# Splitting the LoRA factor a0 ahead of weight unit 2 in an fp32-accurate adapter network

### What is the reference?

```python
def _L0_cond_ref(x, adapter_mapping, W, b, lora_As, lora_Bs):
    SCALING = 2.0
    base_out = jnp.einsum('bti,oi->bto', x, W) + b
    A = lora_As[adapter_mapping]                        # a0: 1024 x 16 per batch element
    Bm = lora_Bs[adapter_mapping]                       # b0: 16 x 1024
    lora_h = jnp.einsum('bti,bir->btr', x, A)
    lora_out = jnp.einsum('btr,bro->bto', lora_h, Bm)
    return base_out + lora_out * SCALING

x = x + _L0_cond_ref(x, ids0, W, b, lora_As, lora_Bs)   # x is 8 x 256 x 1024
x = x + _L1_cond_ref(x, W_gate, W_up, W_down, A_gate, B_gate, A_up, B_up, A_down, B_down, ids1, 0)
#   gate and up: 1024 x 2752 each; silu(gate) * up; down: 2752 x 1024; a LoRA term on each
x = x + _L2_cond_ref(x, A2, B2, ids2)
x = x + _L3_cond_ref(x, A3, B3, ids3)
```

### What was edited?

Each of the two engines takes the a0 factor out of its place behind unit 2 and does it right ahead of unit 2. The instructions, their number and the gather stay as they are, and so does TensorE's list.

```diff
@@ ScalarE @@
             for n in range(len(W_PARTS)):
+                if W_PARTS[n][0] == 2:
+                    a0_hi()
                 first_hi(n)
                 if n == 0:
                     first_x_hi(0)
                 if n + 1 < len(X_PARTS):
                     first_x_hi(n + 1)
-                if W_PARTS[n][0] == 2:
-                    a0_hi()
             b0_hi()
@@ VectorE @@
             for n in range(len(W_PARTS)):
+                if W_PARTS[n][0] == 2:
+                    a0_lo()
                 first_lo(n)
                 if n == 0:
                     first_x_lo(0)
                     find_rows()
                 if n + 1 < len(X_PARTS):
                     first_x_lo(n + 1)
-                if W_PARTS[n][0] == 2:
-                    a0_lo()
             dve.wait_ge(bias_mask_in, 16)
```

### What did one profiled run look like?

One profiled execution on the slowest core, in us unless ns is written; L12 is line 12 of the kernel. 1 busy time (PEld: TensorE's weight loads), 2 busy tenths in 40 slices (PEclk: granted clock), 3 DMA queues, 4 the chain that ended last, 5 costly groups with the idle time before them and its releaser, 6 DMA issues.

```text
span 244.4 us, 3577 instructions; the slowest of 8 cores (241.2 to 244.4 us)
## 1 busy us (share of the span) xinstructions
PE 233.9 (96%) x1400; PEld 207.3 (85%) x1400; DVE 160.0 (65%) x250; ACT 130.0 (53%) x215; POOL 18.9 (8%) x35
## 2 busy tenths in 40 slices
PE   7976999999999999999999999999999999999991
PEld 7955889888888888888888888888988888888980
DVE  1446699779966687657888657866856565565222
ACT  3435564478755567545777547755744443333011
POOL 8500110004300100000300000000000000000000
PEclk9999999999999999999999999999999999999997
DMA  5999767346997475453597553444485554700005
GB/s 88 273 256 305 242 191 210 152 173 194 260 301 279 168 240 188 170 196 91 188 264 261 186 186 117 173 174 172 176 274 174 172 172 178 233 22 0 3 0 172
DMA packets 8624, 44.43 MB, mean 182 GB/s; under 512 B 1088, under 2 KB 1744, under 8 KB 4384
## 3 DMA queue, kind: packets, MB, share of 16 engines
q1 hardware_dynamic: 7344, 40.11, 49.5%
q0 software_dynamic: 1120, 3.84, 6.5%
q10 hardware_dynamic: 144, 0.26, 0.4%
HBM read 43.16 MB, written 1.05 MB: 181 GB/s over the span
## 4 chain that ended last, share of the span: by engine, by line
PE 80%; DVE 9%; DMA 5%; SPq 2%; ACT 2%; issue 1%; ACTq 0%
PE acc L800 75%; DMA raw<-in_weights 5%; PE proj L800 4%; DVE wlo L562 4%; SPq L271 1%; DVE res L660 1%; DVE res L664 1%; DVE x_both L562 1%; ACT whi L357 1%; SPq L267 1%; ACT res L552 0%; ACT rows_hi L357 0%; DVE r_gu L654 0%; DVE r_uv L654 0%; DVE r_up L654 0%
## 5 line engine op out<-in xcount | busy, mean ns | idle before, releaser
L800 PE MATMUL acc<-x_both,whi 128*128 128x512 f32 (+1 forms) x400 | 136.4, 384 | 1.5 <-DVE x_both L562 0.7
L562 DVE TENSOR_TENSOR wlo<-raw,whi 128x1024 fp32r<-128x1024 f32 (+2 forms) x76 | 88.7, 1167 | 32.9 <-ACT whi L357 32.8
L800 PE MATMUL acc<-x_both,wlo 128*128 128x256 f32 x384 | 107.5, 280 | 0.0
L357 ACT ACTIVATE whi<-raw 128x1024 fp32r<-128x1024 f32 (+2 forms) x76 | 76.4, 1007 | 20.9 <-PE acc L800 13.4
L800 PEld LDWEIGHTS acc<-x_both,whi 128*128 128x128 f32 x400 | 73.9, 188 | 15.5 <-DVE wlo L562 1.0
L800 PEld LDWEIGHTS acc<-x_both,wlo 128*128 128x128 f32 x384 | 72.5, 189 | 1.3
L800 PE MATMUL acc<-act_both,whi 128*128 128x512 f32 (+1 forms) x189 | 59.6, 370 | 0.0
L800 PE MATMUL acc<-act_both,wlo 128*128 128x256 f32 x168 | 47.0, 280 | 0.0
L800 PEld LDWEIGHTS acc<-act_both,whi 128*128 128x128 f32 x189 | 34.1, 188 | 5.8
L800 PEld LDWEIGHTS acc<-act_both,wlo 128*128 128x128 f32 x168 | 31.7, 189 | 0.1
L357 ACT ACTIVATE x_both<-res 128x256 fp32r<-128x256 f32 (+2 forms) x20 | 9.2, 460 | 37.4 <-DVE res L677 16.7
(11 more groups left out here) (124 smaller groups left out, 162.5 us busy)
## 6 DMA issues: line engine op xcount, KB each, us to landing
raw<-in_weights SPq DMA_DIRECT2D x33, 1024.0 KB, 6.4
raw<-in_weights SPq DMA_DIRECT2D x4, 512.0 KB, 11.1
out_y<-res SPq DMA_DIRECT2D x3, 256.0 KB, 3.1
raw<-in_weights SPq DMA_DIRECT2D x4, 128.0 KB, 5.0
res<-in_x SPq DMA_DIRECT2D x2, 256.0 KB, 5.9
raw<-in_weights SPq DMA_DIRECT2D x2, 256.0 KB
raw<-in_last_weights SPq DMA_DIRECT2D x1, 512.0 KB, 3.6
res<-in_x SPq DMA_DIRECT2D x1, 384.0 KB
```

The costliest lines, as they stand in the source:

```text
L357: return nc.scalar.activation(dst, src, ACT.Copy, scale=scale)
L562: return nc.vector.tensor_tensor(dst, src, hi.bitcast(F32), ALU.subtract)
L800: return pe.matmul(dst, stationary, moving, start=start, stop=stop)
```

### What were the times without the change?

| what | value |
|---|---|
| measured, three executions | 248.18, 246.89, 245.5 us (median 246.89) |
| the profiled execution | 246.18 us |
| its span, slowest core (core 6) | 244.4 us |
| spans of cores 0 to 7 | 241.2, 243.7, 242.9, 243.4, 243.0, 242.9, 244.4, 244.3 us |
| TensorE (PE) busy, core 6 | 233.9 us, 96% of the span |
| VectorE (DVE) busy | 160.0 us, 65% |
| ScalarE (ACT) busy | 130.0 us, 53% |
| GpSimd (POOL) busy | 18.9 us, 8% |
| mean granted TensorE clock | 0.993 to 0.997 of full speed on all cores |

### What did the forecast say?

TensorE, busy for 96% of the span, was taken to set the time. The slowest core was to fall from 244.4 to about 243.2 us, a sum of -1.0 to -1.3 us, giving 245.8 us, range 244.3 to 247.4.

### Faster or slower?

The edit hardly moved the run time (-0.47%).

The kernel after took 245.26 us (median of 22 executions) beside 246.08 us for the kernel before on the same chips. The ratio after to before is 0.9953, with a 95% interval of 0.9932 to 0.9973, so a gain of about 0.5%. That is 0.8 us by the medians and 246.08 x 0.0047 = 1.2 us by the ratio. The ratio leaves out the executions that ran in a slower state, while the medians take all 22.

What follows compares the result with a forecast made beforehand.

Steps and rivals of the forecast that it cites:

- The main cause: TensorE ahead of the a0 projection, core 6: 2.03 us wait shrinks as VectorE's 1.23 us on unit 2 no longer precedes a0.
- That unit 2 can afford to come second: ScalarE and VectorE, core 6: unit 2 is split by 21.25 us, and the projection ends near 21.4.
- The arrival of the gather: a0's gather on core 6: issued at 8.55 us, takes 9.9, lands near 18.45, 0.55 us behind unit 2.
- the term on core 6: Start of the a0 projection on core 6: 1.2 us earlier, with the factor split near 19.25 instead of 20.4 us.
- a wait that it is spared early is kept to the end: TensorE's list, almost without a gap: an early spared wait stays gained unless another wait takes its place.
- no new wait or one of a tenth: TensorE behind the a0 projection: unit 2 split by 21.25 us, projection ending near 21.4, so at most a tenth waited.
- win back all of its 1.6 us: TensorE's wait for the a0 factor on core 7: costs 1.6 us, all expected back.
- the 0.6 us forecast for this core: Core 1, at 243.7 us: then among the slowest, gains less, about 0.6 us by estimate.

### Why was the prediction right in its sum and missed a step?

The prediction was 245.8 us with a range of 244.3 to 247.4 and a fall of 1.0 to 1.3 us; measured were 245.26 us, a fall of 0.8 us by the medians and a ratio of 0.9953 (0.9932 to 0.9973), that is 1.2 us. Point by point:

**The main cause was named rightly.** The gain comes from a shorter wait of TensorE ahead of its projection on the factor a0, because VectorE no longer makes the low part of weight unit 2 (1.23 us) before the low part of a0. (ScalarE rounds each piece to a high part, and VectorE then makes the low remainder.) That was the forecast. Before, the low part of a0 began 1.27 us after the high part on core 6; after, 0.55 us. The projection began at 20.47 us before and 18.79 after, the wait fell from 2.03 to 1.12 us. The two halves of the change, run alone, show that the gain needs VectorE. With only ScalarE's half the kernel took 248.06 us beside 246.49, ratio 1.0038 (1.0002 to 1.0074): VectorE then let the high part of a0 lie until unit 2 was rounded and subtracted, and the distance grew to 2.65 us. With only VectorE's half it took 245.76 us, ratio 0.9974 (0.9950 to 0.9997), by the ratios about half of the gain, though the interval does not separate it from the whole. ScalarE's move alone brings no gain; with VectorE's it lets a0 start when its own gather lands, not behind unit 2's rounding of 1.06 us. The Trainium skill, page "Perfetto Trace Analysis", section "Optimization Strategies", advises to "optimize those engines that are blocking the critical path to keep the matmul engine going"; these rows agree, since the same 1.23 us of VectorE's work costs TensorE time ahead of a0 and little behind it.

**That unit 2 can afford to come second was right.** The estimate was that unit 2 would be split at about the end of the projection. On core 6 after, unit 2's low part began at 19.39 us and takes 1.23, so it was whole at 20.62, and the projection ended at 20.93. No wait arose there.

**The arrival of the gather was taken as fixed, and it scatters.** The forecast took the landing at 18.45 us of core 6 and had the projection start near 19.25; it started at 18.79, as the gather landed near 17.84. In the profiled execution after, the eight landings lie between about 16.3 and 17.9 us. This made the term on core 6 too small by 0.5 us, which is luck and not the change.

**The step that failed: "a wait that it is spared early is kept to the end", with no new wait or one of a tenth.** Ahead of unit 4, the first weight unit behind the four that come in parts, a wait of 0.61, 0.67, 0.31 and 0.37 us arose on cores 2, 3, 4 and 5. On core 4 it was for that unit's own load. On all others unit 4 starts at the later of two times: 8.0 to 8.1 us after the projection's start, or 6.56 us after ScalarE takes up unit 3, since unit 3, the second factor b0, the rounding of the projected rows and unit 4 follow each other on ScalarE and VectorE. In the kernel before, the second already ruled on cores 0, 2, 4 and 5, so the 0.57 to 0.80 us that TensorE waited for a0 on three of them were worth little or nothing: on core 2 the projection moved from 18.61 to 18.02 us and unit 4 from 26.85 to 26.82. Only cores 1, 3, 6 and 7 were ruled by a0, and not all of them with room for the whole wait. The forecast had core 7 win back all of its 1.6 us; in that trace the second limit stood at 20.57 + 6.56 = 27.13 us against a start of 27.84, so 0.7 us could be kept. By this estimate core 7 would have stayed at about 243.6 us and the kernel would have gained 0.8 us instead of 1.2. The sum came out because the four cores ruled by a0 were also the four slowest (243.4 to 244.4 us), because the slowest core is what is measured, and because the loads landed sooner in the execution after, with unit 3 taken up at 19.30 us on core 7: unit 4's latest start fell from 28.51 to 26.92 us, while the mean over the cores fell by only 0.86. Part of the latter figures is scatter of the arrivals between two executions.

**What the forecast left out: the clock.** It reckoned with waits alone. On core 1 of the kernel before the granted clock was 0.50 to 0.52 (1.2 instead of 2.4 GHz) between 15 and 18 us, after a wait of 1.93 us for x; that is part of why it came to the a0 wait late and stood only 0.64 us, so the 0.6 us forecast for this core was a fair reading. Such falls cost more elsewhere. Over all the executions timed with the experiments, cores with a mean granted clock of at most 0.990 had spans 1.5 us longer than the others with the kernel before. There were 31 of 240 of them with that kernel, 25 of 88 with only ScalarE's half, 4 of 96 with only VectorE's half. Without them ScalarE's half still costs 0.7 us (243.54 against 242.82 us, mean over the cores), so the main cause stands; VectorE's half gains only 0.07 us in that mean (242.75 us). How much of the change's gain is a shorter wait as such, and how much is fewer low clocks on the slowest core, stays open.

**What is left.** With b0 moved ahead of unit 3 as well, no core waited ahead of unit 4, and its mean start fell by another 0.27 us, yet the ratio was 0.9964 (0.9936 to 0.9992), not told apart from the change. With a0 loaded early by a plain transfer beside the gather, no core waited for a0, and the ratio was 0.9991 (0.9960 to 1.0023). There two cores stood up to 1.8 us at a time for parts of unit 1 and of x, and then worked at a granted clock of 0.50 for some 6 us, which cost one of them an estimated 2.0 us at unit 4; 26 of 96 cores had a mean clock of at most 0.990, about twice the share of the kernel before. So neither remaining wait was shown to be worth time. How much an earlier a0 would be worth with the other loads undisturbed stays open.

### What carries over to other kernels?

When two engines split data in a fixed order for a third, order each list by when the third needs the piece, and move both engines' entries together: one half of such a move can cost nearly as much as the whole one gains (here 0.38%, with an interval from 0.02 to 0.74%, against 0.47%). Before counting a spared wait as a gain, look for the next start behind it that has its own limit from a load or another engine's list, and compute the later of the two times on every core. With eight cores and scattered arrivals, a change is worth what it does on the core that is slowest, so read that core's limit first, and its granted clock beside its waits: with the early load one core was busy for 4.00 of 4.00 us, from 16 to 20 us, at a granted clock of 0.50, and the busy share alone does not show it.

### What did the runs show that was not expected?

TensorE is rigid from unit 4 on. Over some 210 us, up to its last group of matmuls, it kept the same distance to within 0.12 us on all cores of both kernels, so what differs between the cores there was decided in the first 29 us. From that group to the end of the span the cores differ again, by 5.2 to 6.5 us.

What an early wait costs need not end with it. On core 7 of the kernel with the early load of a0, waits of 1.10 and 1.80 us went with a granted clock of 0.50 from 16 to 22 us, and matmul pairs that start every 0.36 us at the full clock started every 0.64 us there.

The gather of a0, 128 rows of 512 bytes, took 7.1 to 9.9 us from issue to landing on the eight cores before and 7.4 to 10.3 us after, with the weight loads under way. The Trainium skill, page "DMA: Bandwidth & Descriptors", section "Anatomy of one DMA — SWDGE (gpsimd) path", has a fit of about 2.0 us plus the bytes at 436 GB/s; taken as one such transfer, 64 KB would come to an estimate of 2.15 us by that page. The measurement decides here: beside this traffic the gather took more than three times as long.
